# Cross-attention and mixture of experts on one core: first weight loads on another queue, and the two rankings of the experts moved on VectorE

### Which function is being tuned?

```python
# x (4, 256, 128), ctx (4, 1601, 128), all float32
x = x + xattn(k=ctx, v=ctx, q=layernorm(x))    # one head of 128, softmax over 1601 keys, biases bq, bv, bo
xf = layernorm(x).reshape(1024, 128)
logits = xf @ router_w + router_b               # 4 experts
top_p, top_i = top_k(softmax(logits), 2)
gates = scatter(top_i, top_p / sum(top_p))      # (1024, 4)
h = silu(einsum('td,edf->etf', xf, w1)) * einsum('td,edf->etf', xf, w3)     # f = 512
out = x + einsum('te,etd->td', gates, einsum('etf,efd->etd', h, w2))
```

### What does the change do?

1. The loads of wq and wk are issued on the sync queue, between x of batch 0 and the context; ScalarE's queue issues only bq, after its table load. The bias of q gets a matmul, a bank and a semaphore of its own, and TensorE runs three matmuls of zeros (KEEP_WARM) behind wq x wk.
2. GpSimd's first copy of the context waits for the first normalised tiles.
3. TensorE makes the scores (0, 0) ahead of the transposes of the context's column groups 2 and 3; VectorE takes the residue of group 1 ahead of q's.
4. VectorE normalises batch 2 (`ln2(B - 2)`) right behind the shift of the first logits, ahead of the comparisons and the ranking.
5. The second ranking is cut into a shift (unit 11), the comparisons (unit 12) and the rest (unit 13), its gates are made at unit 16 and transposed at unit 17; GpSimd's `gate_exp(1)` goes from unit 11 to 13; the residues taken on VectorE are those of units 13 and 14, not 11 and 12.
6. At the end `expert_a` and `expert_b` of unit 31 stand ahead of the last four `last_expert_out`.

```diff
-    LOW_ON_DVE = (11, 12, 30, 31)
+    LOW_ON_DVE = (13, 14, 30, 31)
+    KEEP_WARM = 3
...
-        slots = [("qk_w",), ("xn1T", 0), ("ctxT", 0, 0), ("q", 0)] + [("ctxT", 0, g) for g in range(1, NG)]
+        slots = [("qk_w",), ("xn1T", 0), ("ctxT", 0, 0), ("q_bias",), ("q", 0)] + [("ctxT", 0, g) for g in range(1, NG)]
...
             sp.dma_start(xs[:, 0], xv[:, 0]).then_inc(x0_loaded, 16)
+            sp.dma_start(wq_sb[:, :], wq).then_inc(wqk_loaded, 16)
+            sp.dma_start(wk_sb[:, :], wk).then_inc(wqk_loaded, 16)
             load_ctx(0)
...
+            pool.wait_ge(xn1_ready, NJ)
             context_high(0)
...
-                if n == 11:
+                if n == 13:
                     gate_exp(1)
...
-            act.dma_start(bq_sb[:, :], bq.rearrange("(p o) -> p o", o=1)).then_inc(wqk_loaded, 16)
-            act.dma_start(wq_sb[:, :], wq).then_inc(wqk_loaded, 16)
-            act.dma_start(wk_sb[:, :], wk).then_inc(wqk_loaded, 16)
             nc.scalar.preload_act_table(ACT.Exp)
+            act.dma_start(bq_sb[:, :], bq.rearrange("(p o) -> p o", o=1)).then_inc(bq_loaded, 16)
...
             ctxT_low(0, 0)
+            ctxT_low(0, 1)
             q_low(0)
-            for g in range(1, NG):
-                ctxT_low(0, g)
+            ctxT_low(0, 2)
+            ctxT_low(0, 3)
...
             take_logits(1)
+            shift_logits(0)
+            ln2(B - 2)
+            compare_logits(0)
             rank_experts(0)
-            ln2(B - 2)
             xn2T_low(B - 2)
             make_gates(0)
...
                 if n == 8:
                     take_logits(3)
+                if n == 11:
+                    shift_logits(1)
+                if n == 12:
+                    compare_logits(1)
+                if n == 13:
                     rank_experts(1)
-                if n == 13:
+                if n == 16:
                     make_gates(1)
...
-            pe.wait_ge(wqk_loaded, 48)
-            qk = bank(("qk_w",))
-            nc.tensor.matmul(qk[:, 0:D], wq_sb[:, :], wk_sb[:, :], start=True, stop=True)
-            nc.tensor.matmul(qk[:, D:D + 1], wk_sb[:, :], bq_sb[:, :], start=True, stop=True).then_inc(filled, 1)
+            pe.wait_ge(wqk_loaded, 32)
+            nc.tensor.matmul(bank(("qk_w",))[:, 0:D], wq_sb[:, :], wk_sb[:, :], start=True, stop=True).then_inc(filled, 1)
+            for _ in range(KEEP_WARM):
+                nc.tensor.matmul(scores[:, 0:P], probs[:, 0, 0:P], probs[:, 0, 0:P], start=True, stop=True)
             pe.wait_ge(consts_ready, 1)
             fill_xn1T(0)
             fill_ctxT(0, 0)
+            pe.wait_ge(bq_loaded, 16)
+            open_slot(("q_bias",))
+            nc.tensor.matmul(bank(("q_bias",))[:, 0:1], wk_sb[:, :], bq_sb[:, :], start=True, stop=True).then_inc(filled, 1)
             fill_q(0)
-            for g in range(1, NG):
-                fill_ctxT(0, g)
+            fill_ctxT(0, 1)
...
             score(0, 0)
+            fill_ctxT(0, 2)
+            fill_ctxT(0, 3)
             score(0, 1)
...
-            for n in range(2, UNITS):
+            for n in range(2, UNITS - 1):
                 expert_a(n)
                 expert_b(n)
-                if n >= 3:
+                if n >= 3 and n < UNITS - 2:
                     (expert_out if n - 2 < UNITS - FC else last_expert_out)(n - 2)
                 for s in late.get(n, ()):
                     FILL[s[0]](*s[1:])
+            expert_a(UNITS - 1)
+            expert_b(UNITS - 1)
+            last_expert_out(UNITS - 4)
+            last_expert_out(UNITS - 3)
             last_expert_out(UNITS - 2)
             last_expert_out(UNITS - 1)
```

More of the change, by code:

```diff
@@ L166, in xattn_moe_program @@
         x0_loaded, x_loaded = sem("x0_loaded"), sem("x_loaded")
+        bq_loaded = sem("bq_loaded")
         wqk_loaded, wvo_loaded, small_loaded = sem("wqk_loaded"), sem("wvo_loaded"), sem("small_loaded")
@@ L183, in xattn_moe_program @@
         pv_done = sem("pv_done")
+        q_rounded, q_split = sem("q_rounded"), sem("q_split")
         pc_copied = sem("pc_copied")
@@ L195, in xattn_moe_program @@
         dve_step = sem("dve_step")
-        READERS = {"qk_w": "A", "woT": "A", "vo_w": "A", "out_bias": "A", "xn1T": "A", "q": "AD", "ctxT": "AD",
+        READERS = {"qk_w": "A", "q_bias": "A", "woT": "A", "vo_w": "A", "out_bias": "A", "xn1T": "A", "q": "Q", "ctxT": "AD",
                    "probsT": "A", "probsT_split": "AD", "attn": "D", "xn2T": "AD", "logits": "D", "gates": "A",
@@ L234, in xattn_moe_program @@
         late = {2: [("logits", 2), ("attn", 3)], 3: [("gates", 0)], 5: [("xn2T", 3)], 7: [("logits", 3)],
-                15: [("gates", 1)], 20: [("outT", 0), ("outT", 1)], UNITS: [("outT", 2), ("outT", 3)]}
+                17: [("gates", 1)], 20: [("outT", 0), ("outT", 1)], UNITS: [("outT", 2), ("outT", 3)]}
         for u in sorted(late):
@@ L461, in take_q @@
                 s = ("q", b)
+                if b == 0:
+                    act.wait_ge(act_took, takes(("q_bias",), "A"))
                 take(s)
                 nc.scalar.activation(q_hi[:, b % 2, :], bank(s)[:, 0:S], ACT.Identity,
-                                     bias=q_bias[:, 0:1]).then_inc(act_took, 1)
+                                     bias=q_bias[:, 0:1]).then_inc(q_rounded, 1)
             def take_ctxT(b, g):
@@ L513, in weight_high @@
                 nc.scalar.activation(w_hi[:, e, which, :], w_raw[:, k % RAW, :], ACT.Copy).then_inc(wh_ready, 1)
-            act.dma_start(bq_sb[:, :], bq.rearrange("(p o) -> p o", o=1)).then_inc(wqk_loaded, 16)
-            act.dma_start(wq_sb[:, :], wq).then_inc(wqk_loaded, 16)
-            act.dma_start(wk_sb[:, :], wk).then_inc(wqk_loaded, 16)
             nc.scalar.preload_act_table(ACT.Exp)
+            act.dma_start(bq_sb[:, :], bq.rearrange("(p o) -> p o", o=1)).then_inc(bq_loaded, 16)
             take(("qk_w",))
-            qk = bank(("qk_w",))
-            nc.scalar.activation(q_bias[:, :], qk[:, D:D + 1], ACT.Copy, scale=SCALE)
-            nc.scalar.activation(qk_w[:, :], qk[:, 0:D], ACT.Copy, scale=SCALE).then_inc(act_took, 1)
+            nc.scalar.activation(qk_w[:, :], bank(("qk_w",))[:, 0:D], ACT.Copy, scale=SCALE).then_inc(act_took, 1)
             def take_weights(s, dst):
@@ L528, in _ @@
             take_ctxT(0, 0)
+            take(("q_bias",))
+            nc.scalar.activation(q_bias[:, :], bank(("q_bias",))[:, 0:1], ACT.Copy, scale=SCALE).then_inc(act_took, 1)
             take_q(0)
@@ L695, in q_low @@
             def q_low(b):
-                s = ("q", b)
-                dve.wait_ge(act_took, takes(s, "A"))
-                nc.vector.scalar_tensor_tensor(q_lo[:, b % 2, :], bank(s)[:, 0:S], q_bias[:, 0:1],
+                dve.wait_ge(q_rounded, b + 1)
+                nc.vector.scalar_tensor_tensor(q_lo[:, b % 2, :], bank(("q", b))[:, 0:S], q_bias[:, 0:1],
                                                q_hi[:, b % 2, :].bitcast(F32), ALU.add,
-                                               ALU.subtract).then_inc(dve_took, 1)
+                                               ALU.subtract).then_inc(q_split, 1)
             def weight_low_late(k):
@@ L745, in take_logits, with half_logits, shift_logits @@
                 dve.wait_ge(dve_took, takes(s, "D"))
[L747 to L751, removed]
+            def half_logits(half):
+                return logits[:, half * TPH:(half + 1) * TPH, :]
+            def shift_logits(half):
+                lg = half_logits(half)
                 then(nc.vector.tensor_reduce(top[:, :], lg, AXX, ALU.max))
@@ L755, in rank_experts, with compare_logits @@
                                         ALU.subtract).then_inc(shift_ready, 1)
+            def compare_logits(half):
+                lg = half_logits(half)
+                as_j = lg.rearrange("p t (o j) -> p t o j", o=1).broadcast_to([P, TPH, E, E])
+                as_e = lg.rearrange("p t (e o) -> p t e o", o=1).broadcast_to([P, TPH, E, E])
                 nc.vector.tensor_tensor(greater[:, :, :, :], as_j, as_e, ALU.is_gt)
                 then(nc.vector.tensor_tensor(equal[:, :, :, :], as_j, as_e, ALU.is_equal))
+            def rank_experts(half):
                 then(nc.vector.tensor_tensor(equal[:, :, :, :], equal[:, :, :, :],
@@ L938, in emptied @@
             def emptied(old):
-                if READERS[old[0]].endswith("D"):
+                if old[0] == "q":
+                    pe.wait_ge(q_split, old[1] + 1)
+                elif READERS[old[0]].endswith("D"):
                     pe.wait_ge(dve_took, takes(old, "D"))
@@ L992, in score @@
                 if j == 0 and h == 0:
-                    pe.wait_ge(act_took, takes(("q", b), "A"))
+                    pe.wait_ge(q_rounded, b + 1)
                 if t >= 1:
@@ L1008, in score @@
                 if j == 0 and h == 0:
-                    pe.wait_ge(dve_took, takes(("q", b), "D"))
+                    pe.wait_ge(q_split, b + 1)
                 for c0, c1 in pieces:
```

### Where does the old version spend its time?

The page is one execution under the profiler, slowest core; times in us unless marked ns, Lnnn a source line. Parts: engine busy times, 40 slices in busy tenths (PEclk is TensorE's granted clock), DMA queues, the critical chain, the costliest instruction groups (busy, mean ns, idle before and its releaser), DMA issues.

```text
span 152.8 us, 2386 instructions
## 1 busy us (share of the span) xinstructions
PE 142.4 (93%) x789; PEld 120.5 (79%) x789; DVE 99.3 (65%) x225; ACT 89.7 (59%) x183; POOL 78.7 (52%) x72
## 2 busy tenths in 40 slices
PE   7897889999999999999979999989999999999981
PEld 7776768899999989998958887856868888787861
DVE  2458978767787585833968555977663946263773
ACT  3163698788578855788224777463565365665540
POOL 2830147036927580964783556339276566556700
PEclk9999999999999999999999999999999999999999
DMA  5989800003100400050000371000007002000002
GB/s 130 363 206 386 256 0 4 0 0 93 53 0 0 132 9 0 0 137 4 0 0 0 122 270 28 2 0 0 0 4 275 0 0 73 0 0 0 0 0 69
DMA packets 7509, 10.00 MB, mean 65 GB/s; under 512 B 1189, under 2 KB 5066, under 8 KB 7242
## 3 DMA queue, kind: packets, MB, share of 16 engines
q1 hardware_dynamic: 7066, 9.73, 19.2%
q10 hardware_dynamic: 432, 0.13, 0.4%
HBM read 9.31 MB, written 0.54 MB: 65 GB/s over the span
## 4 chain that ended last, share of the span: by engine, by line
PE 71%; DVE 13%; issue 7%; ACT 4%; POOL 4%; POOLq 0%; DVEq 0%; ACTq 0%
PE scores L950 8%; PE scores L952 8%; PE scores L951 8%; PE acc L950 6%; PE acc L952 6%; PE acc L951 6%; PE transit L986 5%; PE acc L1033 4%; PE scores L1006 3%; PE scores L1011 3%; PE scores L1007 3%; DVE row_max L663 2%; PE transit L977 2%; DVE xn L646 2%; POOL probsT_lo L430 2%
## 5 line engine op out<-in xcount | busy, mean ns | idle before, releaser
L430 POOL TENSOR_TENSOR probsT_lo<-probs,probsT_hi 128x512 fp32r<-128x512 f32 x19 | 24.1, 1269 | 19.8 <-ACT probsT_hi L589 19.8
L950 PE MATMUL scores<-xn2T_hi,w_hi 128*128 128x512 f32 x64 | 26.2, 410 | 0.0
L951 PE MATMUL scores<-xn2T_lo,w_hi 128*128 128x512 f32 x64 | 25.3, 395 | 0.0
L952 PE MATMUL scores<-xn2T_hi,w_lo 128*128 128x512 f32 x64 | 25.3, 395 | 0.0
L868 DVE TENSOR_TENSOR probs<-scores,probs 128x512 f32<-128x512 f32 x20 | 13.8, 689 | 16.1 <-ACT probs L583 10.3
L589 ACT ACTIVATE probsT_hi<-probs 128x512 fp32r<-128x512 f32 x20 | 12.7, 634 | 19.6 <-DVE probs L868 19.6
L583 ACT ACTIVATE probs<-scores 128x512 f32<-128x512 f32 x31 | 18.1, 587 | 1.4 <-PE scores L952 1.4
L348 POOL TENSOR_TENSOR rstd<-var_eps,neg_half 128x2 f32<-128x2 f32 x8 | 5.7, 711 | 22.7 <-DVE var_eps L641 22.6
L430 POOL TENSOR_TENSOR probsT_lo<-ctx_sb,probsT_hi 128x512 fp32r<-128x512 f32 x9 | 11.7, 1297 | 10.7 <-ACT probsT_hi L589 10.7
L663 DVE TENSOR_REDUCE row_max<-scores 128x1 f32<-128x1024 f32 (+1 forms) x16 | 15.6, 987 | 2.0 <-PE scores L1011 1.6
L487 ACT ACTIVATE probs<-scores,neg_max 128x1024 f32<-128x1024 f32 (+1 forms) x16 | 14.8, 929 | 1.8 <-DVE neg_max L667 1.8
(11 more groups left out here) (168 smaller groups left out, 345.3 us busy)
## 6 DMA issues: line engine op xcount, KB each, us to landing
w_raw<-in_L_ffn_w_dram SPq DMA_DIRECT2D x12, 256.0 KB, 3.0
ctx_sb<-gates_scratch SPq DMA_DIRECT2D x2, 1024.0 KB, 4.4
ctx_sb<-in_ctx_dram SPq DMA_DIRECT2D x6, 256.0 KB, 3.3
ctx_sb<-in_ctx_dram SPq DMA_DIRECT2D x3, 512.0 KB, 6.3
out_dram<-x_sb SPq DMA_DIRECT2D x4, 128.0 KB, 1.9
x_sb<-in_x_dram SPq DMA_DIRECT2D x1, 384.0 KB, 5.3
ctx_sb<-in_ctx_dram SPq DMA_DIRECT2D x4, 32.5 KB
x_sb<-in_x_dram SPq DMA_DIRECT2D x1, 128.0 KB, 2.5
```

Source lines behind the costliest of these rows:

```text
L430: nc.gpsimd.tensor_tensor(h_lo[:, n % 3, :], h_f[n % 3], h_hi[:, n % 3, :].bitcast(F32), ALU.subtract).then_inc(hl_done, 1)
L950: nc.tensor.matmul(dst, lhs_hi, rhs_hi, start=first, stop=False)
L951: nc.tensor.matmul(dst, lhs_hi, rhs_lo, start=False, stop=False)
L952: return nc.tensor.matmul(dst, lhs_lo, rhs_hi, start=False, stop=last)
```

### How fast was the old version?

| | us |
|---|---|
| time, median of 3 (lowest to highest) | 154.56 (154.27 to 155.04) |
| the profiled execution's own time | 154.55 |
| its span | 152.8 |
| TensorE matmul busy | 142.4 (93%) |
| VectorE busy | 99.3 (65%) |
| ScalarE busy | 89.7 (59%) |
| GpSimd busy | 78.7 (52%) |
| TensorE in the chain that ended last | 71% of the span |
| VectorE in it | 13% |

### What was predicted before the run?

The prediction took TensorE to bound the kernel from unit 2 on; gains of 1.0 (norm), 1.4 (second ranking) and 0.3 (start) sum to 2.7 us, off 154.56 giving 151.9 us, range 150.7 to 153.6.

### Did it help?

The edit cost 1.1% of the run time.

| | before | after |
|---|---|---|
| time, median (lowest to highest), us | 154.42 (154.27 to 155.04, 4 runs) | 155.87 (155.67 to 155.96, 4 runs) |
| ratio after / before, 95% interval | | 1.0106 (1.0064 to 1.0148) |
| the profiled execution's own time | 154.55 | 155.92 |
| its span | 152.8 | 154.1 |

The change makes the kernel 1.45 us slower, 0.9%; 151.9 us was predicted. The kernel before has two starts, which differ by 1.5 us in its time (31 runs beside the first experiments: 12 at 152.7 to 153.2, 19 at 154.1 to 155.6); the four runs in the table and the trace shown ahead of the prediction have the later one, and so stretches of traces are compared from unit to unit, apart from the start.

A forecast was written before the change was run, and what follows sets the result against it.

The forecast's parts named there:

- the norm of batch 2 ahead of the ranking: Batch 2's normalising, put ahead of the ranking on VectorE, ends nearly all of TensorE's 1.06 us wait: -1.0 us.
- the second ranking in pieces: Ranking between products of units 8 and 9 loses 2.0 us; in pieces it costs less: -1.4 us.
- the start: Holding GpSimd's copy back gives 0.8 us; maxima still following all four residues give most back: -0.3 us.
- that lag may stop TensorE again: Units 13 and 14 carry two residues, a rank piece and a combine on VectorE; allowed for in the -1.4 us.
- The sentence on the slow side: Maxima 1.0 us later, lag in units 13 to 16 costing 2.0 and 1.2 us, norm's 1.0 off: 155.8 us; slower 0.06.

The follow-up runs named there:

- the first experiments: Norm alone, ranking in pieces alone, those pieces with residues of units 11 and 12, start in old order, each against the kernel before, 154.30 us beside them.

### Why was the prediction wrong?

The forecast was 151.9 us, by a sum of -2.7 us: -1.0 for the norm of batch 2 ahead of the ranking, -1.4 for the second ranking in pieces, -0.3 for the start. Measured was +1.45 us (155.87 against 154.42), and all three terms failed: the second ranking by 2.4 us, the norm by 1.0 and the start by 0.7. A unit below is one of 32 equal pieces of the expert part, 2.10 us of matmuls on TensorE; its product is made on VectorE, ScalarE rounds the product's high part, and the residue is the low part that is left. "From unit 0 to 30" is from the start of unit 0 to that of unit 30. The kernel before has two starts, 1.5 us apart in its time; the four runs of 154.42 us and its trace have the later one.

1. **The main cause is the second ranking in pieces, +0.98 us of the 1.33 us by which the traces differ at unit 30.** The forecast saw the pile-up ("that lag may stop TensorE again") and priced it at 0.6 us: 2.0 to win, 1.4 kept. The gain at the old place was smaller than the 2.0: from unit 8 to 12 TensorE took 0.82 us less, and with the pieces alone 0.98, nearly all at unit 11 (2.09 us instead of 3.09); of the rest, which the forecast also put down to the ranking's place, what unit 13 lost stayed (2.66 us before, 3.10 in the change). And units 13 and 14 then hold, in VectorE's one queue, two residues, each with 0.70 us of idle time for ScalarE's high part ahead of it, the end of the ranking and a combine (an expert's output times its gates, added up) of 0.68 and 0.69 us. Unit 15's product is pushed to 114.27, GpSimd's residue of it ends at 116.98, and unit 17 to 18 takes 3.87 us instead of 2.10. With the pieces alone in the kernel before, unit 0 to 30 took 75.42 us against 74.80 (+0.62) and the time was 155.01 against 154.30 us. With the same pieces but the residues of units 11 and 12 on VectorE (and GpSimd's exponentials at unit 11), the wait was gone (2.12 us), the stretch took 74.40 us, and the kernel 152.58 us. So the two residues (with the exponentials, which moved together with them) cost 1.0 us at the new place, and the pieces themselves gain 0.4. The times of whole runs agree when like starts are compared: 153.53 against 152.96 us for the pieces alone, 152.57 with the residues put back, at the early start. The forecast should have laid the queue out from product to product: two products and two residues of 0.6 us each, two waits of 0.7, the rest of the ranking 0.8 and the combine 1.4 are 6.2 us from unit 13's product to unit 15's (108.06 to 114.27), against the 4.2 us of two units on TensorE.

2. **The norm's -1.0 us was won ahead of unit 2 and lost again before unit 8.** TensorE's wait of 1.06 us went, and it took 10.56 us from unit 0 to 2 instead of 11.81. From unit 2 to 8 it took 15.27 instead of 14.04 and gave it all back. The forecast took TensorE to be the bound from unit 2 on, where it waits for nothing in the kernel before; but a cycle only just hidden beneath it set the same pace: product on VectorE, high part, rounding of a late weight and silu on ScalarE, next product, 2.40 us a round against 2.34 us, TensorE's mean over units 2 to 7 in the kernel before (2.10 us of matmuls of the unit, and the logits and transposes between). It starts from unit 2's product, and the norm's place does not bring that forward: it comes 13.48 us after unit 0 began before and 13.47 after in the change. Before, it waited last for TensorE's scores (0.29 us); in the change it stands behind the first gates, and these behind GpSimd's exponentials, which end 12.73 us after unit 0's start where they ended 12.34 after it, since GpSimd's residue ahead of them took 1.68 us instead of 1.30 beside the normalising and the comparisons. That is argued from the traces; that the cycle takes the gain back is shown by an experiment. With the norm's move alone the stretch from unit 0 to 30 took 74.80 us, as before. With the move, and the late weights rounded behind the silu, the products came every 1.88 us, unit 2 to 8 took 14.25 us, so that 1.05 of the 1.26 us won ahead of unit 2 were kept, and the kernel took 151.54 us against 153.29 (4 runs; unexpected gains from unit 8 on are in it).

3. **The start gave +0.35 us and not -0.3, against the start that the trace of before shows.** The forecast counted 0.8 us for the normalising without GpSimd's copy beside it, and it did go from 1.44 to 0.60 us. That the transposes behind the first scores push the maxima out was said too; their price, 0.5 of the 0.8 us, was not worked out. The scores wait for group 1's residue, the transposes of group 2 stand behind them and begin at 10.82, and the second scores wait 1.35 us for what comes of them: the maxima start at 12.83. With the weight loads, the zeros and the held copy of the change but the old order, they started at 11.28 and the kernel took 152.85 us; with the new order, 13.09 and 154.96 us. The order costs 1.8 us (unit 0 at 68.10 against 66.27), the rest of the start gains 1.2 (66.27 against 67.45). Against the kernel before's other, earlier start the rest gains next to nothing (152.85 against a median of 152.96 us), and the change's start loses 1.9 to 2.1 us: in two runs that kept the old start, the traces begin unit 0 at 65.67 and 65.89, where the change begins it at 67.80. Against that start this, and not the ranking, would be the largest loss.

4. The move of unit 31's matmuls ahead of the last outputs was given nothing in the sum, and has nothing: from unit 30 to the end 10.55 us before, 10.52 after.

The sentence on the slow side (about 155.8 us) named two of the causes, a late start of the maxima and the lag in units 13 to 16, with sizes too large, 1.0 us for 0.37 and 3.2 us for the 1.77 by which unit 17 grew; the third, that the norm gains nothing, it did not have. That its sum comes within 0.1 us of the measured 155.87 is luck: the norm's 1.0 us, wrongly taken off, hides the two sizes. 0.06 was too little for a slower kernel: the order of work in the queues, on record in the diff, has both named causes in it.

Left open: in the whole change the ranking's part costs 0.98 us, alone 0.62. The 0.36 us lie between unit 8 and 17; unit 9's product starts 4.92 us after unit 8 in the change and 4.54 with the ranking alone, and the releaser that the profile names for it had ended 0.30 us earlier. Which wait makes it is open.

### What carries over to other kernels?

An engine that waits for nothing in a stretch need not stay the bound once it arrives there 1 us earlier: follow the chain of the other engines through the same stretch, and compare its round (here 2.40 us) with the engine's own (2.10 to 2.34 us); what the slower of them does not gain is given back at the next place where they meet. When work is moved in an in-order queue, write out the queue at the new place from one deadline to the next, waits inside it counted as work, and put no two pieces that themselves wait (a residue behind a high part) beside the largest item (a combine). Work issued ahead of something independent must be ready: here scores that waited for a residue held back transposes that do not need it. And where a kernel has two starts, compare runs of the same start, or stretches of traces behind it: with the norm's move alone the medians differed by 1.2 us (153.10 against 154.30), and like starts by 0.1 or less.

### What did the runs show of the hardware?

The kernel before has two starts, 1.5 us apart. TensorE's transposes of the context (ns min/median/max) in the trace of before:

```profile
L977 PE MATMUL transit<-ident,ctx_sb x8: 273/421/421, 8.8 to 10.2; 128*128 128x128 f32 x8
```

and in the run of the ranking alone, whose start is that of before:

```profile
L992 PE MATMUL transit<-ident,ctx_sb x8: 272/272/273, 7.4 to 8.2; 128*128 128x128 f32 x8
```

Four of them start in 0.86 us in the one (7.04 to 7.90, when the next matmul starts) and eight in 0.87 us in the other (7.44 to 8.31), a factor of two, as of TensorE's two levels of 1.2 and 2.4 GHz; in the one the last transposes before 10 us are still at the slow pace, in the other the two small matmuls at 5.87 already take 0.28 us, which take 0.43 at 6.01 in the slow case. Both had run zeros at the slow pace from 1.04 to 4.82 and then waited for wk. The length of that wait doesn't decide it: it was 0.61 us in the trace of before and 0.89 in that of the norm with the weights behind the silu (both slow), 0.73 and 0.94 in those of the ranking alone and with its residues put back (both fast). The granted clock in the rows of 5 to 10 us reads 1.00 in the trace of before and doesn't show it. The Trainium skill, "TensorE: Matmul & The Clock Gate", Part 1 (what's actually happening), says that the number of matmuls at the slow clock changes from run to run of one kernel. The traces agree, as far as these kernels do the same up to that point, and so do the two groups of times of the kernel before. With the weight loads and zeros of the change, all 10 runs in the old order lay between 152.43 and 153.41 us; which of the two does it was not tried.

VectorE's multiplication of two small tiles in SBUF in the first ranking of the changed kernel took 1.19 us beside GpSimd's residue (both end at 77.7), and 0.22 us in the second ranking. In the trace of before it took 1.33 us, from 75.68 to 77.01, beside a residue from 75.63 to 76.93. The residue and the multiplication of before, then the two multiplications of the changed kernel:

```profile
75.63 1.30 POOL L430 TENSOR_TENSOR probsT_lo<-probs,probsT_hi 128x512 fp32r<-128x512 f32 x1 [0.54 <-ACT probsT_hi L589]
75.68 1.33 DVE L758 TENSOR_TENSOR equal<-equal,below 128x64 f32<-128x64 f32 x1
...
76.55 1.19 DVE L771 TENSOR_TENSOR equal<-equal,below 128x64 f32<-128x64 f32 x1
...
110.06 0.22 DVE L771 TENSOR_TENSOR equal<-equal,below 128x64 f32<-128x64 f32 x1
```

The Trainium skill, "SBUF — State Buffer", Who interferes with whom, has the rule: an elementwise operation of VectorE with both inputs in SBUF contends with a GpSimd operation that reads SBUF, and the issue order decides which of them waits. The traces agree beside the residue. Beside GpSimd's exponentials they show no wait: these read two tiles in SBUF too and ran from 108.83 to 111.72, and the multiplication at 110.06 took 0.22 us.
